# Pooling by attention with a layer norm: another order of GpSimd's products and spreads, 8 rows of the last tile on GpSimd, fused mask and maximum for lone tiles

### Which function is being tuned?

```python
scores = jnp.einsum('bld,d->bl', x, w_att) + b_att[0]
mask = jnp.arange(200)[None, :] < lengths[:, None]
attn = softmax(where(mask, scores, -inf), axis=-1)
pooled = jnp.einsum('bld,bl->bd', x, attn)
mu, var = mean(pooled), var(pooled)
out = (pooled - mu) * rsqrt(var + 1e-5) * ln_gamma + ln_beta
```

### What does the change do?

GpSimd does nothing but products in an even tile. In an odd tile t it spreads tile t - 3, multiplies both parts of t, and spreads t - 2; in the last tile the spread of 29 stands between the two parts. ScalarE takes a pair's exponentials behind the fourth row of the first part, where it took them behind the fifth. GpSimd and ScalarE have 8 rows of the last tile, which leaves 17 to VectorE. The mask and the maximum of the two tiles that go alone (30 and 31) are one instruction, and VectorE begins a pair's steps behind 5 of its rows, where it began them behind 6.

```diff
--- before.py
+++ after.py
@@ -12,6 +12,7 @@
 P = 128
 LN_EPS = 1e-5
 MASKED = -3.0e38
+LOWEST = -3.4e38
 
 
 def attention_pool_layernorm(nc, x, lengths, w_att, b_att, ln_gamma, ln_beta, out):
@@ -37,7 +38,9 @@
     LATE_LOADS = ((0, 12), (12, ROWS))
     LAST_LOADS = ((0, 9), (9, 17), (17, 22), (22, ROWS))
     POOL_PARTS = ((7, 12), (12, 16))
-    LAST_POOL_PARTS = ((3, 6), (6, 9))
+    LAST_POOL_PARTS = ((3, 7), (7, 11))
+
+    EXPS_BEHIND = 4
     POOL_ROWS = 9
 
     END_SPREADS = ((0, 5), (5, 14), (14, ROWS))
@@ -299,20 +302,18 @@
             pool.wait_ge(zeros_written, 1 + BUFS)
             pool.wait_ge(w_rep_ready, 1)
 
-            def multiply(g, i):
-                if since(g, i, 2):
+            def multiply(g, i, n):
+                parts = pool_parts_of(g, i)
+                lo, hi = parts[n]
+                if n == 0 and since(g, i, 2):
                     pool.wait_ge(act_scores, tile(g, i) - 1)
-                waited = -1
-                for lo, hi in pool_parts_of(g, i):
-                    k = load_with(g, i, hi - 1)
-                    if k > waited:
-                        wait_landed(pool, g, i, k)
-                        waited = k
-                    first = pool_parts_of(g, i)[0][0]
-                    pool.tensor_tensor(pool_prods[:, i % 2, lo - first:hi - first, :],
-                                       xs[i % SLOTS][:, lo:hi, :],
-                                       w_rep[:, :].unsqueeze(1).to_broadcast([P, hi - lo, D]),
-                                       ALU.mult).then_inc(prods_ready, 1)
+                k = load_with(g, i, hi - 1)
+                if n == 0 or k > load_with(g, i, lo - 1):
+                    wait_landed(pool, g, i, k)
+                first = parts[0][0]
+                pool.tensor_tensor(pool_prods[:, i % 2, lo - first:hi - first, :], xs[i % SLOTS][:, lo:hi, :],
+                                   w_rep[:, :].unsqueeze(1).to_broadcast([P, hi - lo, D]),
+                                   ALU.mult).then_inc(prods_ready, 1)
 
             def spread(g, i):
                 b, half = i % BUFS, i % 2
@@ -326,14 +327,16 @@
                     ALU.mult).then_inc(weights_ready, 1)
 
 
-
             def step(g, i):
-                multiply(g, i)
-                if since(g, i, 3) and not is_last(g, i):
+                behind = i % 2 == 1 and since(g, i, 3)
+                if behind:
                     spread(g, i - 3)
-                if isinstance(g, int) and tile(g, i) == LAST - 1:
+                multiply(g, i, 0)
+                if behind and is_last(g, i):
                     spread(g, i - 2)
-                    spread(g, i - 1)
+                multiply(g, i, 1)
+                if behind and not is_last(g, i):
+                    spread(g, i - 2)
 
             each_tile(pool, step)
             spread(LAST_ROUND, SLOTS - 2)
@@ -423,6 +426,9 @@
                     act.wait_ge(prods_ready, 2 * tile(g, i) + n + 1)
                     for j in range(lo, hi):
                         sum_row(g, i, j)
+                        if n == 0 and j == lo + EXPS_BEHIND - 1 and since(g, i, 2) and i % 2 == 0:
+                            exponentials(g, i - 2, pair_of(g, i) - 1)
+                            exponentials(g, i - 1, pair_of(g, i) - 1)
                     if n == 0 and is_first(g, i):
                         act.wait_ge(rest_ps_ready, 1)
                         act.copy(rest_rep[:, :], z_ps[:, D:3 * D + 1]).then_inc(rest_rep_ready, 1)
@@ -430,9 +436,6 @@
                         negate_mean(g + i // SLOTS - 1)
                     if n == 0 and is_last(g, i):
                         exponentials(g, i - 1, LAST_PAIR)
-                    elif n == 0 and since(g, i, 2) and i % 2 == 0:
-                        exponentials(g, i - 2, pair_of(g, i) - 1)
-                        exponentials(g, i - 1, pair_of(g, i) - 1)
                     elif n == 0 and since(g, i, 5) and i % 2 == 1:
                         copy_partial(g, i - 5)
                 if is_first(g, i):
@@ -632,7 +635,17 @@
                               neg_batch_max[:, v, :].unsqueeze(2).to_broadcast([P, QUAD // SEGS, SEGS])
                               ).then_inc(neg_max_ready, 1)
 
+
+            def mask_and_max(c, k, m, back, n):
+                first = base(k, m) - back
+                b, h, v = first % BUFS, first % 2, first // 2 % 2
+                dve.wait_ge(dve_scores, number(k, m) - back + 1)
+                dve.wait_ge(act_scores, number(k, m) - back + 1)
+                dve.tensor_tensor_reduce(masked[:, b, :], scores[:, b, :], penalty[:, number(k, m) - back, :], 1.0, LOWEST,
+                                         ALU.add, ALU.max, seg_max[:, v, h:h + 1]).then_inc(seg_max_ready, 1)
+
             CHAIN = (mask, segment_max, turn, across_segments, turn_back)
+            LONE_CHAIN = (mask_and_max, turn, across_segments, turn_back)
 
             def reciprocals(lo, hi):
                 dve.wait_ge(std_ready, 1 if hi < ROUNDS else 2)
@@ -646,12 +659,12 @@
             dve.tensor_copy(sel_ps, sel[:, TB:2 * TB]).then_inc(sel_ps_ready, 1)
             dve.wait_ge(sel_ps_ready, 1)
 
-            CHAIN_AT = 6
+            CHAIN_AT = 5
 
             def step(k, m):
                 links, c, back, n = (), None, 2, 2
                 if k is None and m == LAST:
-                    links, c, back, n = CHAIN, LAST_PAIR, 1, 1
+                    links, c, back, n = LONE_CHAIN, LAST_PAIR, 1, 1
                 elif base(k, m) % 2 == 0 and (k is not None or m >= 2):
                     links = CHAIN
                     c = m // 2 - 1 if k is None else LOOPED // 2 * k + (HEAD_DVE + m) // 2 - 1
@@ -674,7 +687,7 @@
                     step(k, m)
             for m in range(HEAD_DVE + LOOPED * PASSES, TILES):
                 step(None, m)
-            for link in CHAIN[:-1]:
+            for link in LONE_CHAIN[:-1]:
                 link(LAST_PAIR + 1, None, LAST, 0, 1)
 
             dve.wait_ge(probs_ready, LAST)
```

### Where does the old version spend its time?

The page is one execution under the profiler, slowest core; times in us unless marked ns, Lnnn a source line. Parts: engine busy times, 40 slices in busy tenths (PEclk is TensorE's granted clock), DMA queues, the critical chain, the costliest instruction groups (busy, mean ns, idle before and its releaser), DMA issues.

```text
span 140.0 us, 6289 instructions
## 1 busy us (share of the span) xinstructions
PE 67.3 (48%) x1704; PEld 57.4 (41%) x1704; DVE 122.9 (88%) x1131; ACT 106.4 (76%) x676; POOL 120.4 (86%) x116
## 2 busy tenths in 40 slices
PE   3050003863854443485444445585434444457970
PEld 2020003652844443364444444364334444447850
DVE  1569798988989899989989899989899999999833
ACT  1377677884878798898878787998878898996660
POOL 7257659978999999999999999999999999999852
PEclk9999999999599999559999999569999999999997
DMA  4999999999999999999999999999999999992002
GB/s 100 439 424 432 434 416 424 430 422 417 428 433 416 419 433 417 422 430 424 421 424 443 413 428 432 424 421 428 439 400 422 414 416 419 418 400 102 5 5 75
DMA packets 6662, 52.87 MB, mean 378 GB/s; under 512 B 757, under 2 KB 1400, under 8 KB 3448
## 3 DMA queue, kind: packets, MB, share of 16 engines
q1 hardware_dynamic: 6192, 52.50, 89.9%
q10 hardware_dynamic: 456, 0.20, 0.5%
HBM read 52.43 MB, written 0.26 MB: 376 GB/s over the span
## 4 chain that ended last, share of the span: by engine, by line
DMA 52%; POOL 18%; issue 11%; PE 8%; ACT 5%; SPq 2%; DVE 1%; POOLq 0%; ACTq 0%; DVEq 0%
DMA x_slots<-r_padded_embeddings_dram 52%; POOL pool_prods L312 12%; PE partial_ps L495 7%; POOL weights L322 6%; ACT pool_prods L374 3%; SPq L257 2%; ACT probs L383 1%; PE raw_ps L515 1%; ACT partial L409 0%; DVE result L705 0%; DVE stats L696 0%; ACT std L457 0%; POOLq L304 0%; DVE turned L620 0%; DVE neg_max L631 0%
## 5 line engine op out<-in xcount | busy, mean ns | idle before, releaser
L596 DVE SCALAR_TENSOR_TENSOR dve_prods<-x_slots,vec_ps 128x128 f32<-128x128 f32 x515 | 113.4, 279 | 8.0 <-DMA x_slots<-r_padded_embeddings_dram 7.6
L374 ACT ACTIVATE pool_prods<-pool_prods 128x128 f32<-128x128 f32 x285 | 84.1, 296 | 23.7 <-POOL pool_prods L312 23.7
L312 POOL TENSOR_TENSOR pool_prods<-x_slots,w_rep 128x640 f32<-128x640 f32 (+1 forms) x64 | 88.4, 1403 | 13.8 <-DMA x_slots<-r_padded_embeddings_dram 13.7
L495 PE MATMUL partial_ps<-x_slots,weights 128*32 128x128 f32 x1600 | 62.4, 298 | 61.0 <-POOL weights L322 60.9
L495 PEld LDWEIGHTS partial_ps<-x_slots,weights 128*32 128x32 f32 x1600 | 52.2, 119 | 69.0 <-POOL weights L322 67.8
L374 ACT ACTIVATION_READ_ACCUMULATOR pool_prods<-pool_prods 128x1 f32 x285 | 53.2, 187 | 0.0
L596 DVE DVE_READ_ACCUMULATOR dve_prods<-x_slots,vec_ps 128x1 f32 x515 | 42.1, 82 | 0.0
L322 POOL TENSOR_TENSOR weights<-probs,sel 128x400 f32<-128x400 f32 x31 | 26.8, 869 | 0.5 <-ACT probs L383 0.5
L383 ACT ACTIVATE probs<-masked,neg_max 128x25 f32<-128x25 f32 x32 | 9.6, 302 | 1.4 <-DVE neg_max L631 1.4
L515 PE MATMUL raw_ps<-partial,fold 128*32 128x128 f32 x32 | 6.7, 292 | 0.4 <-ACT partial L409 0.4
L383 ACT ACTIVATION_READ_ACCUMULATOR probs<-masked,neg_max 128x1 f32 x32 | 6.0, 187 | 0.0
(11 more groups left out here) (52 smaller groups left out, 28.9 us busy)
## 6 DMA issues: line engine op xcount, KB each, us to landing
x_slots<-r_padded_embeddings_dram SPq DMA_DIRECT2D x25, 1600.0 KB, 13.5
x_slots<-r_padded_embeddings_dram SPq DMA_DIRECT2D x5, 832.0 KB, 13.5
x_slots<-r_padded_embeddings_dram SPq DMA_DIRECT2D x5, 768.0 KB, 11.9
x_slots<-r_padded_embeddings_dram SPq DMA_DIRECT2D x3, 512.0 KB, 5.7
x_slots<-r_padded_embeddings_dram SPq DMA_DIRECT2D x2, 576.0 KB, 8.4
x_slots<-r_padded_embeddings_dram SPq DMA_DIRECT2D x1, 320.0 KB, 13.1
x_slots<-r_padded_embeddings_dram SPq DMA_DIRECT2D x1, 192.0 KB, 13.2
out_dram<-result ACTq DMA_DIRECT2D x1, 192.0 KB, 2.1
```

The lines of the kernel that those rows point to most:

```text
L312: pool.tensor_tensor(pool_prods[:, i % 2, lo - first:hi - first, :], xs[i % SLOTS][:, lo:hi, :], w_rep[:, :].unsqueeze(1).to_broadcast([P, ...
L374: done = act.activation(prods, prods, ACT.Copy, accum_out=scores[:, i % BUFS, j:j + 1])
L495: done = pe.matmul(into[PB * q:PB * (q + 1), 0:D], weights[:, b, j, :], xs[i % SLOTS][:, j, :], start=(m < GROUPS), stop=(m >= 2 * ROWS - ...
L596: done = dve.scalar_tensor_tensor(dve_prods[:, h, n, :], row_of(k, m, j), 1.0, w_ps, ALU.mult, ALU.mult, accum_out=scores[:, b, j:j + 1])
```

### What were the times without the change?

| what | value |
|---|---|
| time, median of 3 runs | 142.1 us (141.61 to 142.27) |
| the profiled execution | 141.74 us, span 140.0 us |
| busy over the span | DVE 122.9 (88%), POOL 120.4 (86%), ACT 106.4 (76%), PE 67.3 (48%) |
| busy from 40 to 60 us | DVE 19.33, POOL 18.82, ACT 16.23 of 20; DMA share 1.01, 422 GB/s |
| busy from 110 to 120 us | DVE 10.00, POOL 10.00, ACT 8.87 of 10; DMA share 1.02 |
| one row on DVE (L596) | 279 ns, read of the sum overlapped |
| one row on ACT (L374) | 296 ns, and 187 ns for the read of the sum |
| an exponential on ACT (L383) | 302 ns, and 187 ns for the read of the sum |
| products on POOL (L312) | 1403 ns in the mean, 5 and 4 rows |
| a spread on POOL (L322) | 869 ns |
| result of the last round | DVE at 137.36 us, its store 1.9 us to landing |

### Did it help?

Run time went up by 0.95%.

The changed kernel takes 143.32 us (143.26 to 143.45, 4 runs) against 142.03 us before (141.61 to 142.27, 4 runs); the ratio is 1.0095 [1.0067, 1.0123]. A second comparison, on the chip of the last two experiments, gave 143.34 us against 141.78 us, a ratio of 1.0110 [1.0095, 1.0126].

The account below looks back on a forecast made before the run. Loads bound the kernel until about 105 us, then GpSimd's pairs and ScalarE's last rows; a mask 1.45 us later less 0.2 us for fusing gave +1.25 us, so 143.3 us, range 141.8 to 144.9.

Parts of the forecast that it names:

- GpSimd would stand idle for 0.5 us in each pair: GpSimd, behind an even tile's products: spread could start about 119.06 us, products end near 118.56; a pair takes 7.64 us.
- The wait is hidden while the loads bind: GpSimd's pairs: 7.64 us against about 7.7 us of loading, so hidden until about 105 us, not behind it.
- VectorE's own rows are off the path: Last tile: two rows fewer on VectorE (0.4 us) and its shorter chain give nothing, since ScalarE ends last.
- The eighth row's share: Last tile: 1.3 us for each four rows, ScalarE's last four ending near 133.1 us; no separate size for the eighth.
- The fused mask and maximum give 0.2 us: Softmax of the last tile on VectorE: one instruction for mask and maximum gives back 0.2 us.
- Slots freed earlier give nothing: Loads: the earlier release of slots gains nothing, as the DMA queues are full.
- The time: Whole kernel: 143.3 us, slower by 0.9%; chance 0.58 of slower by over 0.5%.
- the sum of +1.25 us: End of the kernel: mask of tile 31 starts 1.45 us later, less 0.2 us from the fused mask and maximum.
- The way to a faster kernel that the prediction held open: Exponentials in time, VectorE's rows last, mask about 1 us earlier: 141.0 us; chance of over 0.5% faster 0.17.

Follow-up runs that it names:

- the last two experiments: Changed kernel with GpSimd's order of before and 6 last-tile rows: 141.54 us, ratio 0.9985; then the changed kernel itself again: 143.34 us, 1.0110; kernel before there 141.78 us.

### Why was the prediction right, and which terms were off?

The prediction was 143.3 us, 0.9% slower, and 143.32 us was measured. Its sum went from GpSimd's new order to the last row of ScalarE to the mask of tile 31, the first step of the last tile's softmax, which VectorE takes and on which the end of the kernel hangs. Taken step by step:

- **GpSimd would stand idle for 0.5 us in each pair.** Right, and this is the main cause of the measured outcome. Behind each even tile's products GpSimd waited 0.46 to 0.63 us for ScalarE's exponential, 15 times and 8.0 us in all, where it had waited once. Near the end, where no load held it up, two tiles took 7.65 us, as forecast (7.64), instead of 7.13. With GpSimd's order of before put back alone the kernel took 142.50 us (ratio 1.0048, against 1.0095 and 1.0110 for the whole change). With only the early spread moved between the two parts of the next products, so that two tiles took 7.14 us again, it took 142.65 us (1.0054). With the exponentials one row later, which makes each wait 0.3 us longer, it took 146.92 us (1.0373).
- **The wait is hidden while the loads bind.** Nearly, not wholly. The prediction set 7.64 us for two tiles against about 7.7 of loading, a margin of about 0.05 us. But from tile 6 to tile 24 two tiles took GpSimd 7.73 us in the mean, against 7.71 before, and behind tile 6 (32.02 us) it didn't wait for a load at all (5 times in all instead of 26): it set the pace itself. So the products of tile 24 began 0.37 us late (101.63 instead of 101.26), a term that the prediction put at nothing, and the three pairs behind it took 23.03 us and not 22.92. Those of tile 30 began at 124.66 where 124.2 was forecast, and the mask at 133.61 us and not at 133.15. Why the waits differ from pair to pair (0.46 to 0.60 us from tile 6 on) stays open.
- **VectorE's own rows are off the path.** Right for the changed kernel, where VectorE stood idle 0.83 us ahead of the mask. But the prediction left out that VectorE, too, would come late: it waited 1.1 us for ScalarE's scores ahead of the masks of three pairs, and its own 17 rows ended at 132.78 us, where 19 had ended at 131.37.
- **The eighth row's share.** The prediction counted longer products and four rows in the last tile but spoke of the waits alone as the loss. With the old order in both, 8 rows instead of 6 in the last tile took the kernel from 0.9985 to 1.0048, 0.9 us (the mask began at 132.50 instead of 131.60), since ScalarE, not VectorE, ends last there. In the new order the same step costs only 0.0002 to 0.0017, 0.0 to 0.2 us, which the intervals don't tell from nothing: with 6 rows VectorE has 19, comes late by its waits for ScalarE and ends last itself, its mask starting at 133.12 us with no wait. So the two parts don't add up. The order alone, on 6 rows, costs 1.5 us (0.9985 to 1.0093); on top of the 8 rows it costs 0.7 to 0.9 us. The order is thus the larger part, and the eighth row by itself no small one.
- **The fused mask and maximum give 0.2 us.** Right: from the mask of tile 31 to its exponential went 1.07 us instead of 1.27. With neither the new order nor the 8 rows, the kernel took 141.54 us, 0.15% under the one before (0.9985 [0.9976, 0.9994]). The Trainium skill (VectorE: DVE Perf Modes, Rules for kernel authors) advises, for chained operations on VectorE, against fusing them for speed, and says that their number is what to bring down. The trace agrees with the second: one instruction of 0.18 us stands where two of 0.18 us stood, and the chain is 0.20 us shorter. Fusing is how their number fell here, so as far as the first half speaks against that, the measurement decides.
- **Slots freed earlier give nothing.** Right. The loads' median time from issue to landing rose from 13.5 to 17.0 us, and the rate from 40 to 60 us stayed what it was, 424 GB/s against 422. The earlier issue went into longer queueing.
- **The time.** The mask began 0.46 us later than forecast, but the measured median lies on the forecast. The profiled spans differ by 1.7 us and the medians by 1.3 us; the second comparison gave 1.56 us. The forecast was added to the 142.1 us of the table before; beside the experiments that same kernel took 141.84 and 141.78 us. The exact hit is therefore in part luck: the sum of +1.25 us was 0.46 us too small, and the time that it was added to was about 0.3 us above the two later ones.

The way to a faster kernel that the prediction held open, exponentials in time and VectorE's own rows last, was not the one taken: VectorE waited 0.83 us for ScalarE's last row instead of 0.33.

### What carries over to other kernels?

Where an engine takes its instructions one behind the other, as GpSimd does here, an operation moved ahead of independent work must have its input by then. Compare its new place with the time at which its input is ready: here the spread's place came 2.75 us behind the start of the products and its input 3.25 us behind it. Count the difference in every round in which nothing else makes the engine wait. Where another limit hides such a wait by as little as the 0.05 us reckoned with here, it doesn't count as hidden. Follow the wait to the engines that are fed from the delayed one, too: VectorE lost 1.1 us by it. And before rows are moved between engines in the last tile, look at which engine's row ends last there: two rows taken from VectorE helped nothing while VectorE was waiting for ScalarE, which had got them.

### What was not expected of the hardware?

The step from the fourth to the fifth row, 0.29 us of work on ScalarE, cost 3.6 us of time (143.32 to 146.92). It lifted GpSimd's two tiles from 7.72 to 7.98 us in the mean from tile 6 to tile 30, in a kernel where GpSimd already set the pace at the loads' 7.7 us and nothing was left to hide it. And while the loads' time from issue to landing grew by 3.5 us (13.5 to 17.0 in the median), their rate stayed where it was, 424 GB/s against 422.
